# Expert tiles of 128 rows: first layer with the rows held still, weights moving in 512 columns

**Profile.** How to read it: one execution, slowest core, us unless ns; L and a number is a source line. 1 busy time by engine, 2 the same in 40 slices (tenths; PEclk the granted TensorE clock), 3 DMA queues, 4 the chain that set the end, 5 groups by cost and what they waited for, 6 DMA issues and landing times. The chain is left out here.

```text
span 561.6 us, 9295 instructions
## 1 busy us (share of the span) xinstructions
PE 501.6 (89%) x3110; PEld 383.3 (68%) x3110; DVE 409.4 (73%) x723; ACT 331.4 (59%) x495; POOL 182.5 (32%) x193
## 2 busy tenths in 40 slices
PE   4689999999999999894408999999999999999993
PEld 3244545555554645352108999999999999999993
DVE  4744779697978786879447787687778868777861
ACT  1637656556565663450127777676887767678760
POOL 6950242434534353333410232213123221322311
PEclk9989999999999999998658999999999999999998
DMA  6741030130301020201159666766777577577500
GB/s 182 231 134 47 0 94 1 34 99 20 113 19 66 0 77 0 76 29 47 53 200 348 212 220 201 251 246 198 260 248 232 184 256 245 197 244 232 165 20 19
DMA packets 56201, 77.23 MB, mean 138 GB/s; under 512 B 9034, under 2 KB 47051, under 8 KB 56160
## 3 DMA queue, kind: packets, MB, share of 16 engines
q1 hardware_dynamic: 52144, 65.50, 36.2%
q0 software_dynamic: 4016, 11.20, 5.6%
HBM read 65.50 MB, written 11.77 MB: 138 GB/s over the span
## 5 line engine op out<-in xcount | busy, mean ns | idle before, releaser
L1253 POOL DMA_INDIRECT out<-o,o_idx x39 | 61.9, 1588 | 211.7 <-DVE o L1342 170.4
L1403 PE MATMUL O<-w_h,h_h 128*128 128x256 f32 x312 | 91.7, 294 | 1.1 <-DVE h_l L1328 0.5
L1403 PE MATMUL O<-w_h,h_l 128*128 128x256 f32 x312 | 88.2, 283 | 0.0
L1403 PE MATMUL O<-w_l,h_h 128*128 128x256 f32 x312 | 88.2, 283 | 0.0
L1390 PE MATMUL S<-xeT_h,w_h 128*128 128x256 f32 (+1 forms) x240 | 67.7, 282 | 2.1 <-DVE xeT_l L1333 2.1
L1390 PE MATMUL S<-xeT_l,w_h 128*128 128x256 f32 (+1 forms) x240 | 67.9, 283 | 0.0
L1390 PE MATMUL S<-xeT_h,w_l 128*128 128x256 f32 (+1 forms) x240 | 67.8, 282 | 0.0
L1328 DVE TENSOR_TENSOR h_l<-h_f,h_h 128x512 fp32r<-128x512 f32 x78 | 51.9, 687 | 21.3 <-ACT h_h L1288 21.3
L1062 PE MATMUL O<-p_f,vbd 128*128 128x512 f32 x128 | 62.3, 600 | 1.5 <-issue 1.5
L1315 DVE TENSOR_TENSOR w_l<-w_raw,w_h 128x2048 fp32r<-128x2048 f32 x23 | 52.6, 2289 | 13.1 <-ACT w_h L1275 13.1
L1403 PEld LDWEIGHTS O<-w_h,h_h 128*128 128x128 f32 x312 | 59.4, 190 | 3.5 <-DVE h_l L1328 2.8
(11 more groups left out here) (175 smaller groups left out, 1118.4 us busy)
## 6 DMA issues: line engine op xcount, KB each, us to landing
w_raw<-W SPq DMA_DIRECT2D x46, 1024.0 KB, 6.6
g<-bins SPq DMA_DIRECT2D x16, 260.0 KB, 3.0
xt<-x SPq DMA_DIRECT2D x8, 512.0 KB, 4.7
pay<-x SPq DMA_DIRECT2D x8, 512.0 KB, 3.6
bins<-padding POOLq DMA_DIRECT2D x2, 1170.0 KB, 7.8
mi<-mask SPq DMA_DIRECT2D x8, 128.0 KB, 4.5
miT<-maskT SPq DMA_DIRECT2D x8, 128.0 KB, 2.7
g<-bins SPq DMA_DIRECT2D x7, 130.0 KB, 2.1
```

What stands on the lines that cost most here:

```text
L1253: pool.indirect_dma_start(out=out_rows, out_offset=bass.IndirectOffsetOnAxis(ap=o_idx[b.h][:, t:t + 1], axis=0), in_=o_sb[b.h][:, t, :], i ...
L1403: mm = pe.matmul(O[t][:, 0:H], hh[b.h][:, f, z], ww[b.h][:, f, :], start=(f == 0 and n == 0), stop=(f == FC - 1 and n == 2))
```

**Old kernel.**

| | us |
|---|---|
| median of 3 runs | 563.61 (561.93 to 565.57) |
| the profiled execution | 563.27, its span 561.6 |
| TensorE matmul busy | 501.6 (89%) |
| VectorE busy | 409.4 (73%) |
| ScalarE busy | 331.4 (59%) |
| mean granted TensorE clock | 0.962 of full speed |

**Reference program.**

```python
x = x + tanh(g_xattn[0]) * xattn(layernorm(x), ctx_1024, ctx_1024, mask, Wq, ..., bo)
x = x + tanh(g_ffn[0]) * ffn(layernorm(x), Wr, br, W1, W2)
...
def ffn(h, Wr, br, W1, W2):            # 4096 rows of 256, 8 experts, F = 1024
    route = sigmoid(x @ Wr + br)
    max_prob, max_ind = max(route, axis=1), argmax(route, axis=1)
    for e in range(8):
        mask = (max_ind == e)[:, None]
        y = gelu(x @ W1[e], approximate=False) @ W2[e]
        out = out + mask * y
    return out * max_prob
```

**Modification.** For a tile of 128 rows (`a.n == 1`) the first layer holds 128 rows as the stationary operand and moves the weights in 512 columns, six matmuls for each of two banks. GELU gives h_f with the rows on the partitions, four transposes for each bank turn it (into the banks T0 and T1), and only then are the high and low parts made, from the turned result. TensorE has an order of its own for such a step (`step_single`): the second half of the previous tile's second layer comes after the first layer, between the transposes. In the step after it, the turn of the next tile's rows comes ahead of the whole second layer (`lead` is 0, formerly 2 of 8 chunks).

```diff
@@ ScalarE
-                    act.wait_ge(s["gelu_done"], a.u0 + u + 1)
-                    act.copy(unit_of(h_h, a, u), h_f[u][:].rearrange("p (f n) -> p f n", n=a.w)).then_inc(s["h_hi"], 1)
+                    if a.n == 2:
+                        act.wait_ge(s["gelu_done"], a.u0 + u + 1)
+                        act.copy(unit_of(h_h, a, u), h_f[u][:].rearrange("p (f n) -> p f n", n=a.w)).then_inc(s["h_hi"], 1)
+
+                def hidden_high(a, u):
+                    act.wait_ge(s["hT_done"], 2 * a.singles + u + 1)
+                    act.copy(unit_of(h_h, a, u), turned_hidden(u)).then_inc(s["h_hi"], 1)
...
+                        if a.n == 1:
+                            for u in range(a.nu):
+                                hidden_high(a, u)
@@ VectorE, hidden_low
+                    z = turned_hidden(u) if a.n == 1 else h_f[u][:].rearrange("p (f n) -> p f n", n=a.w)
+                    dve.tensor_tensor(unit_of(h_l, a, u), z, unit_of(h_h, a, u).bitcast(f32), ALU.subtract)\
+                       .then_inc(s["h_ready"], 1)
@@ TensorE
+                def first_layer_rows(a, u):
...
+                    z = slice(u * F // 2, (u + 1) * F // 2)
+                    terms = [(xx[:, c, 0:HT], w[:, c, z]) for c in range(HC) for w, xx in
+                             ((w1_h[a.h], xeT_h), (w1_l[a.h], xeT_h), (w1_h[a.h], xeT_l))]
+                    for n, (l, r) in enumerate(terms):
+                        mm = pe.matmul(HB[u][:], l, r, start=(n == 0), stop=(n == len(terms) - 1))
+                    mm.then_inc(s["l1_done"], 1)
+
+                def turn_hidden(a, u):
+                    pe.wait_ge(s["gelu_done"], max(a.u0 + u + 1, a.bank_free(2 + u)))
+                    for f in range(FC // 2):
+                        mm = pe.transpose(turned_hidden(u)[:, f, :], h_f[u][:, f * P:(f + 1) * P], identf[:])
+                    mm.then_inc(s["hT_done"], 1)
...
+                def step_single(a, b):
+                    second_layer(b, 0, range(0, FC - 3))
+                    turn(a)
+                    second_layer(b, 0, range(FC - 3, FC))
+                    for u in range(2):
+                        first_layer_rows(a, u)
+                    second_layer(b, 1, range(0, 4))
+                    turn_hidden(a, 0)
+                    second_layer(b, 1, range(4, 6))
+                    turn_hidden(a, 1)
+                    second_layer(b, 1, range(6, FC))
+
                 def step(w, a, b):
-                    lead = 0 if b is None else FC - 2 if b.n == 2 else 2
-                    if b is not None:
+                    if a is not None and a.n == 1:
+                        step_single(a, b)
+                        return
+                    lead = 0 if b is None or b.n == 1 else FC - 2
+                    if lead:
                         second_layer(b, 0, range(0, lead))
```

More of the change, by code:

```diff
@@ L80, in __init__ @@
         self.u0 = 2 * self.v0
+        self.singles = sum(tile_halves(i) == 1 for i in range(k))
         self.s0 = sum(tile_halves(i) for i in range(k % 2, k, 2))
@@ L273, in build @@
             "w1_hi", "w1_ready", "w2_hi", "w2_ready", "xe_ready", "xeT_done", "xeT_hi", "xeT_ready",
-            "l1_done", "gelu_done", "h_hi", "h_ready", "y_done", "o_ready",
+            "l1_done", "gelu_done", "hT_done", "h_hi", "h_ready", "y_done", "o_ready",
         )}
@@ L1205, in unit_of, with turned_hidden @@
             return z[a.h][:, unit(a, u).start:unit(a, u).stop, 0:a.w]
+        def turned_hidden(u):
+            return HB[2 + u][:].rearrange("p (f n) -> p f n", n=HT)
         def turned(a):
@@ L1327, in hidden_low @@
                     dve.wait_ge(s["h_hi"], a.u0 + u + 1)
-                    dve.tensor_tensor(unit_of(h_l, a, u), h_f[u][:].rearrange("p (f n) -> p f n", n=a.w),
-                                      unit_of(h_h, a, u).bitcast(f32), ALU.subtract).then_inc(s["h_ready"], 1)
+                    z = turned_hidden(u) if a.n == 1 else h_f[u][:].rearrange("p (f n) -> p f n", n=a.w)
+                    dve.tensor_tensor(unit_of(h_l, a, u), z, unit_of(h_h, a, u).bitcast(f32), ALU.subtract)\
+                       .then_inc(s["h_ready"], 1)
                 def rows_low(a):
@@ L1383, in first_layer @@
                     wait(pe, s["gelu_done"], a.bank_free(u))
+                    if a.k and tile_halves(a.k - 1) == 1 and u >= 2:
+                        pe.wait_ge(s["h_ready"], Tile(a.k - 1).u0 + u - 1)
                     for f in unit(a, u):
@@ L1391, in first_layer @@
                     mm.then_inc(s["l1_done"], 1)
+                def first_layer_rows(a, u):
+                    if u == 0:
+                        pe.wait_ge(s["xeT_ready"], a.k + 1)
+                        pe.wait_ge(s["w1_ready"], w1_count(a))
+                    wait(pe, s["gelu_done"], a.bank_free(u))
+                    z = slice(u * F // 2, (u + 1) * F // 2)
[9 more added lines that the diff above has]
+                    mm.then_inc(s["hT_done"], 1)
                 def second_layer(b, t, chunks):
```

**Outcome.** The kernel now needs 5.7% more time.

The changed kernel takes 596.7 us (median of 4 runs, 595.05 to 598.21), the kernel before beside it 563.65 us: ratio 1.0567, 95% interval 1.0535 to 1.0599. It is 33 us slower, in the direction forecast, but nearly twice as far. The profiled execution after has a span of 595.9 us.

The account below looks back on a forecast made before the run. TensorE was taken to bound this part, through its chain of waits. Despite 1.6 us saved by engine time, an idle of some 4.5 us left 2.5 us lost in each of seven tiles, 17.5 us: 581 us, range 574 to 588.

Parts of the forecast that it names:

- The saving: 128-row tile's first layer on TensorE: 5.33 us becomes 2.88 plus 0.88 for transposes, saving 1.6 us in seven tiles, 11 us.
- The mechanism of the loss: After a 128-row tile's step, TensorE idles some 4.5 us until VectorE's output, the row load and normalization allow the next turn.
- the granted clock: TensorE: new idle gaps may also cost a little granted clock; no size given, only the range reaches further up.
- the 17.5 us forecast: Second layer after a 128-row tile ends near 400.0 against 397.45 us: 2.5 us lost in each of seven tiles.
- The other side: Rows' load or VectorE's wait is shorter, TensorE doesn't stop, 1.6 us saved seven times: 552 us; faster by over 1%: 0.05.

**Why the prediction was right in its direction and wrong in its size.**

The main cause of the slowdown is the new order of TensorE's work in the step of a 128-row tile, and not the new form of the first layer. With the new order put alone into the kernel before, the time rose from 564.9 to 609.55 us; with the new form and the new order kept, but the next rows loaded and normalized in time, it fell to 552.6 us.

**The saving: right.** The prediction took 12 matmuls of 512 columns to last as long as 24 of 256 columns, 2.88 us, and eight transposes 0.88 us, instead of 5.33 us for the 48 narrow matmuls: 1.6 us saved in each of seven tiles, 11 us. They took 2.87 us and 0.88 us. With the rows loaded early into a third buffer and normalized ahead of the output, so that the pause was gone, the kernel was 12.3 us faster than the one before, and the distance of three tiles fell from 32.9 to 31.3 us.

**The mechanism of the loss: right.** The second half of the previous tile's second layer was moved behind the first layer. VectorE's program still had its output ahead of the split of the next weights and the normalization of the next rows, and those rows are loaded only when that output is written. TensorE's next work is the turn of those rows. The prediction expected output, load and normalization to hold TensorE for 4.5 us per tile; measured were 4.52 us in the third of the seven tiles, and 32.4 us in all seven, 4.6 us each on average. When the load alone was freed by a third buffer, the time stayed at 596.2 us: output, weights' split and hidden split (0.5 + 2.3 + 0.7 us) stood in front of the normalization anyway. Both waits had to go together.

**The step that failed: the granted clock.** The prediction said that the new idle gaps "may also cost a little granted clock", put nothing of it in the sum, and let it only widen the range of 574 to 588 us around the 581 us. It was no small term. After each of the seven pauses the granted clock was low: 0.50 to 0.73 on average in the turn, and 0.63 to 0.71 in the second layer behind it, as half speed (0.50, the 1.2 GHz level) gave way to full speed on the way. The second layer took 4.19 us on average instead of the 2.88 us in the sum, and the four transposes of the turn 1.06 us, where they took 0.67 us at full clock. (0.44 us is their length without a wait; the rest of the 0.67 us is the wait for the second half of the normalized rows.) That is 1.7 us in each of seven tiles, 12 us, on top of the 17.5 us forecast. When TensorE was given 36 matmuls without use in each pause, the time fell by 10.5 us, from 596.7 to 586.2 us, though the turn could start no sooner: in the third of the seven tiles the clock stayed at 1.00 and the second layer took 2.87 us, under the same transfers, so it was not contention. The Trainium skill, "TensorE: Matmul & The Clock Gate", section "HAM oscillation — how this bites in real kernels", describes this pattern: a pause in a loop drops the array to half its clock, and the next burst of matmuls starts slow each time. The trace agrees, with a second layer of 3.89 us or more behind each of the seven pauses.

**What the clock leaves open: a few microseconds.** With TensorE kept busy the kernel was still 21.3 us slower than the one before, and not 17.5. From one 128-row tile to the next the changed kernel lost 4.6 us, 32 us in seven; 17.5 and 12 make 29.5. Two small terms go most of the way: the prediction began TensorE's step at about 382.2 us, where the chain of waits of the kernel before has 382.40, so that everything behind it is 0.2 us late in each tile (1.4 us in seven), and the pauses were 4.63 us on average and not 4.5 (0.9 us).

The profile before had a sign of the clock's part. Its page cuts the span into 40 slices, and gives TensorE's busy share and its granted clock in tenths:

```profile
PE   4689999999999999894408999999999999999993
PEclk9989999999999999998658999999999999999998
```

The clock falls to 0.6 and 0.5 in the two slices around the idle stretch at the start of the second part (the 20th and 21st), and is at 0.8 or 0.9 in the slices in which TensorE is busy for 0.8 or more. A loss by a pause of several microseconds should have been priced as pause plus the work behind it at the low clock.

**The other side** (no pause, 552 us) was named with its time, and that time is what came (552.6 us) once the pause was taken away.

**What to carry to other kernels.**

When work is moved to another place in one engine's order, look first at which other engine's program has a wait for it in the middle, and what stands behind that wait: here VectorE's unmoved output held back the rows on which TensorE's next step began. A pause of TensorE is priced by its own length plus the slow work behind it: here 4.6 us of pause brought about 1.7 us more. And where two waits end close together, removing the one that the chain of waits shows shortens the pause only by their difference: with the load out of the way the pauses here shrank by 0.8 us each, and the time showed no gain.

**What the runs showed of the hardware.**

A shorter pause did not make the slow stretch behind it shorter. With pauses of 4.6 us the second layers behind them took 3.89 to 4.34 us; with pauses of 3.8 us (third buffer alone) 4.36 to 5.06 us, and not less. In the changed kernel the mean clock of a pause was 1.00 or 0.99 in three of the seven and 0.71 or 0.72 in four, so that it fell now at the pause's end and now inside it; in the kernel with the third buffer it was 0.80 to 0.89 in six and 1.00 in one. Behind that one, the first, the clock was still at full speed in the turn, and fell only when TensorE was at work again:

```profile
329.32:333.14 3.82, 0.00 (x0) 0.03 (x1) 3.80 (x5) 0.00 (x0) 2.26 (x1) 1.00 0.28 70
333.14:333.81 0.67, 0.67 (x6) 0.62 (x7) 0.67 (x2) 0.00 (x0) 0.62 (x1) 1.00 0.52 185
333.81:338.17 4.36, 4.36 (x26) 4.36 (x26) 0.85 (x3) 4.18 (x3) 0.36 (x1) 0.61 0.95 312
```

(Stretch in us, its length, busy time of PE, PEld, DVE, ACT and POOL, granted clock, DMA share, GB/s.) What the shorter pauses gained in all, 5.5 us, the work behind them gave back but for 0.7 us. With the new order alone, at pauses of about 4.6 us, the second layers took anything from 3.76 to 5.07 us. What sets the moment at which the clock falls and rises was not tried, so a tenth of a microsecond of pause can't be turned into a time.

For a narrow first layer, 48 matmuls of 128 columns took 5.33 us, 0.111 us each, and 24 of 256 columns 2.88 us, 0.120 us each: half the columns bought 7%. Moving 512 columns took 0.239 us each, twice the 256, so the gain of the wide form comes from leaving the narrow one and not from the width beyond 256.
